# Four graph networks on one core: sweeps in pairs, gates a step ahead, gate moves out of the building, ten of 25 strip groups stored and loaded

## What was changed

- Ranking and sorting: TensorE computes the first layer of the gates of the next group (`gate_hidden`, with ScalarE's `gate_scale`) a step ahead of the second layer of the present one.
- Building: no gate moves; for each block ten of the 25 groups of the one-hot strip by destination are stored to a table `dst_hot`.
- Attention and last network: VectorE makes 15 groups in one instruction; the other ten are loaded from `dst_hot`.
- Sweeps: two sweeps in one block, without a barrier and with the ring going on between them; the second sweep of the first pair waits, tile by tile, for the first one's result.
- `MOVES`: the eight turns of the building go to the sweeps: seven and seven instead of five and five in the first two, five instead of four in each of the other four. Attention keeps 15.

```diff
-MOVES = {"build": (0, 8), "sweep0": (8, 13), "sweep1": (13, 18), "attend": (18, 33), "sweep2": (33, 37), "sweep3": (37, 41),
-         "sweep4": (41, 45), "sweep5": (45, 49)}
+MOVES = {"sweep0": (0, 7), "sweep1": (7, 14), "attend": (14, 29), "sweep2": (29, 34), "sweep3": (34, 39),
+         "sweep4": (39, 44), "sweep5": (44, 49)}
...
+    KEPT = 15
+    dst_hot = dram("dst_hot", (NT, P, (NT2 // GP - KEPT) * P * GP), BF16)
...
-                def turn(i, first, fresh):
+                def turn(i, first, last):
                     for b in range(2):
                         for m in range(2):
-                            n = i * 4 + (2 * b + m)
-                            gate_hidden(pe, gates, n, m, i * 32 + (16 * b + 16), first and b == 0)
-                        if not (first and b == 0):
-                            rank(i if b else i - 1, 1 - b, fresh and not (b and not first))
-                        for m in range(2):
                             gate_out(pe, gates, i * 4 + (2 * b + m), m, first and b == m == 0)
+                            if not (last and b == 1):
+                                gate_hidden(pe, gates, i * 4 + (2 * b + m + 2), m, i * 32 + (16 * b + 32), False)
+                        rank(i, b, first)
...
-                        if with_gates:
-                            gate_hidden(pe, gates, i * 2 + b, b, i * 16 + 16, first)
+                        if with_gates and not (last and b == 1):
+                            gate_hidden(pe, gates, i * 2 + (b + 1), 1 - b, i * 16 + (16 + 16 * b), first and b == 0)
                         sort(i, b, first)
...
                     nc.gpsimd.iota(iota_i[:], pattern=[[1, P], [0, GP]], base=P, channel_multiplier=0).then_inc(pl, 1)
-                    move_gates(pool, "build")
...
                     def step(db, j, first, early):
+                        sp.wait_ge(hots, db + 1)
+                        sp.dma_start(dst_hot[bass.ds(db, 1)].rearrange("a p f -> p (a f)"),
+                                     hot_d[j % 2][:, KEPT:NT2 // GP].rearrange("p g v k -> p (g v k)")).then_inc(hot_out[j % 2], 16)
...
+    def sweep_pair(*jobs):
...
+                    turn(0, 0, True)
+                    for m, job in enumerate(jobs):
+                        if job.tail is not None:
+                            tail_loads(sp, tiles_of[m], job.tail)
+                    for m in range(2):
+                        with sp.Fori(1 - m, NBLK) as i:
+                            turn(m, i, False)
...
+                    def program(m):
+                        def turn(i, bank):
+                            fresh = isinstance(i, int) and i == 0
+                            for kb in range(NBLK):
+                                if m == 1 and fresh and follows:
+                                    pe.wait_ge(ready, kb + 1)
+                                swept(m, i, kb, bank)
+                                if kb == 1 and not (m == 0 and fresh):
+                                    product(*((m - 1, NBLK - 1) if fresh else (m, i - 1)))
+                        alternating(pe, m, turn)
+                    program(0)
+                    program(1)
+                    product(1, NBLK - 1)
...
                 def _(pool):
-                    move_gates(pool, f"sweep{n}")
+                    for m in range(2):
+                        move_gates(pool, f"sweep{n0 + m}")
...
                             if after:
                                 if u == 4:
-                                    hots_of(i, J + 2, slice(0, 12))
-                                if u == 6:
-                                    hots_of(i, J + 2, slice(12, NT2 // GP))
+                                    hots_of(i, J + 2, slice(0, KEPT))
...
+                            if u == 5 and not final:
+                                if J > 0:
+                                    sp.wait_ge(scat, chunk(i, J))
+                                strip(i, J + 1)
...
                                 if u == 2:
-                                    spread(i, J + 1, slice(0, 12), J == 0)
-                                if u == 4:
-                                    spread(i, J + 1, slice(12, NT2 // GP), J == 0)
+                                    spread(i, J + 1, slice(0, KEPT), J == 0)
```

More of the change, by code:

```diff
@@ L636, in take, with turn @@
                     copy.then_inc(taken, 1)
-                def turn(i, first, seconds):
+                def turn(i, first, last, seconds):
                     for b in range(2):
[L640 to L643, removed]
                         for m in range(2):
@@ L646, in turn @@
                             gate_store(act, gates, n, m, n, i * 32 + 16 * b, first and b == 0)
[L647 to L651, removed]
+                            if not (last and b == 1):
+                                gate_scale(act, gates, i * 4 + (2 * b + m + 2), m, False)
+                        take(i, b, seconds[b])
+                for m in range(2):
+                    gate_scale(act, gates, m, m, True)
+                turn(0, True, False, (False, False))
+                turn(1, False, False, (False, True))
+                with act.Fori(2, NCH // 2 - 1) as i:
+                    turn(i, False, False, (True, True))
+                turn(NCH // 2 - 1, False, True, (True, True))
                 for b in range(2):
@@ L744, in sort, with turn @@
                     mm.then_inc(sorted_s, 1)
-                def turn(i, first, with_gates=True):
+                def turn(i, first, with_gates=True, last=False):
                     for b in range(2):
-                        if with_gates:
-                            gate_hidden(pe, gates, i * 2 + b, b, i * 16 + 16, first)
+                        if with_gates and not (last and b == 1):
+                            gate_hidden(pe, gates, i * 2 + (b + 1), 1 - b, i * 16 + (16 + 16 * b), first and b == 0)
                         sort(i, b, first)
@@ L752, in turn @@
                             gate_out(pe, gates, i * 2 + b, b, first and b == 0)
+                gate_hidden(pe, gates, 0, 0, 16, True)
                 turn(0, True)
-                with pe.Fori(1, PAIRS) as i:
+                with pe.Fori(1, PAIRS - 1) as i:
                     turn(i, False)
+                turn(PAIRS - 1, False, last=True)
                 for i in range(PAIRS, NT // 2):
@@ L765, in take, with turn @@
                                    ps_s[:, b, 0:2 * NT].rearrange("p (a k) -> p a k", a=2)).then_inc(taken, 1)
-                def turn(i, first, with_gates=True):
+                def turn(i, first, with_gates=True, last=False):
                     for b in range(2):
-                        if with_gates:
-                            gate_scale(act, gates, i * 2 + b, b, first)
+                        if with_gates and not (last and b == 1):
+                            gate_scale(act, gates, i * 2 + (b + 1), 1 - b, first and b == 0)
                         take(i, b)
@@ L773, in turn @@
                             gate_store(act, gates, i * 2 + b, b, i * 2 + (SG_RANK + b), i * 16, first)
+                gate_scale(act, gates, 0, 0, True)
                 turn(0, True)
-                with act.Fori(1, PAIRS) as i:
+                with act.Fori(1, PAIRS - 1) as i:
                     turn(i, False)
+                turn(PAIRS - 1, False, last=True)
                 for i in range(PAIRS, NT // 2):
@@ L877, in build_blocks @@
             put = [sem(f"m_put{b}") for b in range(2)]
+            hot_out = [sem(f"m_hot_out{b}") for b in range(2)]
             act_units = [u for u in range(UNITS) if u not in ON_DVE]
@@ L1012, in _ @@
                     step(NT - 1, NT - 1, False, False)
+                    for b in range(2):
+                        sp.wait_ge(hot_out[b], 16 * ((NT + 1 - b) // 2))
                     sp.wait_ge(put[0], 32 * 25)
@@ L1435, in _, with sweep_pair_short, base, pieces_of @@
                     move_gates(pool, f"sweep{n}")
-    def sweep_short(n, in_edges, weight, scale, accumulate, tail):
+    def sweep_pair_short(n0, jobs):
         RING = 4
         uses = [len(range(q, NBLK, RING)) for q in range(RING)]
-        tb = n * NBLK
         with ExitStack() as c:
[L1446 to L1460, removed]
+            ring = c.enter_context(nc.sbuf_tensor(f"ring{n0}", [P, RING, NB, BW], BF16))
+            high = c.enter_context(nc.sbuf_tensor(f"high{n0}", [P, BW], F32))
+            low = c.enter_context(nc.sbuf_tensor(f"low{n0}", [P, NB * D], F32))
+            w2 = c.enter_context(nc.sbuf_tensor(f"w2_{n0}", [P, 2, D], F32))
+            tmp = c.enter_context(nc.sbuf_tensor(f"swt{n0}", [P, NB, D], F32))
+            ps_h = c.enter_context(nc.psum_tensor(f"ps_h{n0}", [P, 2, 2, 512], F32))
+            ps_l = c.enter_context(nc.psum_tensor(f"ps_l{n0}", [P, 2, 512], F32))
+            ps_y = c.enter_context(nc.psum_tensor(f"ps_y{n0}", [P, 2, 512], F32))
```

(97 more changed lines are left out.)

117 lines of the change are left out of this document (47 added, 70 removed).

## What the kernel has to compute

```python
edge_index = jnp.stack([src, dst])
h = jnp.maximum(_layernorm(x, axis=-1), 0.0)
x = x + _L0_gnn_ref(h, src, dst, ...)          # twice: D_in^-1/2 A D_out^-1/2 h W + b, relu between
h = jnp.maximum(_layernorm(x, axis=-1), 0.0)
x = x + _L1_gnn_ref(h, src, dst, ...)          # attention: softmax over each node's in-edges, weighted sum
h = jnp.maximum(_layernorm(x, axis=-1), 0.0)
x = x + _L2_gnn_ref(h, edge_index, ...)        # twice: self + 0.5 mean over in-edges + 0.5 mean over out-edges
h = jnp.maximum(_layernorm(x, axis=-1), 0.0)
x = x + _L3_gnn_ref(h, edge_attr_32, ...)      # x_t[src] * gate(edge_attr), summed by dst, layernorm
# in L3:
x_t = _mlp2(x, W1n, b1n, W2n, b2n)
e_t = _mlp2(edge_attr, W1e, b1e, W2e, b2e)     # the gates
msgs = x_t[src] * e_t * dp_scale
aggregated = jax.ops.segment_sum(msgs, dst, num_segments=num_nodes)
```

## The kernel as it stood

| | |
|---|---|
| measured | 5998.64 us, median of 3 runs (5997.0 to 6001.39) |
| profiled execution | 5995.88 us, its span 5994.3 us |
| busy in the span | TensorE 4534.2 us (76%), VectorE 3681.7 (61%), ScalarE 2143.0 (36%), GpSimd 3127.3 (52%) |
| gate moves | 1568 indirect stores, GpSimd 1769.2 us busy |
| ranking | about 113 to 585 us of the span |
| sorting, 700 to 800 us | VectorE 90.59 us busy in 100, TensorE 76.93, DMA share 0.61 |
| building, about 1000 to 1576 us | from 1100 to 1200 us: ScalarE 86.95, VectorE 88.55, GpSimd 86.88 us busy, DMA share 0.79 |
| end of the building | VectorE's last instruction ends at 1576.2 us, GpSimd's last move at 1584.7 us |
| first two sweeps | 1645 to 2189 us; from 1700 to 1800 us TensorE 97.69 us busy, DMA share 1.01 at 368 GB/s |
| last network, 5300 to 5400 us | VectorE 91.67 us busy in 100, TensorE 68.71, GpSimd 79.17, DMA share 0.67 |

### One profiled run, no edit

How to read it: one execution, slowest core, us unless ns; L and a number is a source line. 1 busy time by engine, 2 the same in 40 slices (tenths; PEclk the granted TensorE clock), 3 DMA queues, 4 the chain that set the end, 5 groups by cost and what they waited for, 6 DMA issues and landing times. The chain is left out here.

```text
span 5994.3 us, 148242 instructions
## 1 busy us (share of the span) xinstructions
PE 4534.2 (76%) x58935; PEld 3127.9 (52%) x58935; DVE 3681.7 (61%) x4093; ACT 2143.0 (36%) x5695; POOL 3127.3 (52%) x2864
## 2 busy tenths in 40 slices
PE   1555776877498987988975888858898989767664
PEld 0444665666344453444435887754445445466664
DVE  5777998988611127666658999970011002299997
ACT  0222224888400007888875777740000000100000
POOL 0000002888575727777725887836371736067775
PEclk9666998999798978999997998979997999689998
DMA  5887665877498948888853555529895989366664
GB/s 146 256 254 228 222 227 216 314 309 307 174 368 301 356 165 320 329 327 317 325 197 150 208 207 205 210 86 339 302 363 203 369 301 360 110 212 233 230 230 140
DMA packets 526191, 1516.51 MB, mean 253 GB/s; under 512 B 70918, under 2 KB 382281, under 8 KB 459209
## 3 DMA queue, kind: packets, MB, share of 16 engines
q1 hardware_dynamic: 433226, 1355.76, 62.7%
q0 software_dynamic: 65856, 102.87, 5.1%
q10 hardware_dynamic: 26656, 51.39, 2.3%
HBM read 1084.81 MB, written 425.00 MB: 252 GB/s over the span
## 5 line engine op out<-in xcount | busy, mean ns | idle before, releaser
L211 POOL DMA_INDIRECT gate_b<-mv_rows,mv_idx x1568 | 1769.2, 1128 | 518.1 <-issue 480.4
L3150 POOL TENSOR_TENSOR g_msg<-g_msg 128x455 f32<-128x455 f32 x343 | 543.5, 1595 | 169.5 <-DVE g_msg L2992 169.5
L3117 ACT ACTIVATE g_msg<-g_psg,g_expw 128x64 f32<-128x64 f32 x2401 | 532.8, 363 | 163.7 <-PE g_psg L3063 159.1
L3395 POOL TENSOR_TENSOR q_msg<-q_msg 128x448 f32<-128x448 f32 x343 | 487.0, 1429 | 161.2 <-DVE q_msg L3306 161.2
L1575 DVE COPY high<-ps_h 128x512 f32<-128x512 f32 x42 | 29.0, 691 | 865.3 <-PE ps_l L1526 865.3
L1521 PE MATMUL ps_h<-ring,h 128*128 128x512 bf16 (+1 forms) x2058 | 432.1, 363 | 105.1 <-DMA ring<-adjT_s 83.0
L1562 ACT COPY low<-ps_l 128x448 f32<-128x448 f32 x42 | 22.3, 532 | 1364.4 <-PE ps_l L1526 1364.4
L1521 PE MATMUL ps_h<-ring,other 128*128 128x512 bf16 (+1 forms) x2058 | 431.8, 363 | 68.0 <-DMA ring<-adjT_s 46.7
L841 POOL IOTA f_spare_i<- 128x8 int32 x1 | 0.1, 134 | 915.3 <-POOLq L106 915.3
L196 POOL DMA_DIRECT2D mv_rows<-gate_d x196 | 111.9, 571 | 533.7 <-issue 440.0
L1521 PEld LDWEIGHTS ps_h<-ring,h 128*128 128x128 bf16 x2058 | 194.0, 100 | 326.5 <-issue 144.3
(11 more groups left out here) (396 smaller groups left out, 10669.8 us busy)
## 6 DMA issues: line engine op xcount, KB each, us to landing
ring<-adjT_s SPq DMA_DIRECT2D x196, 1568.0 KB, 9.5
ring<-adj_s SPq DMA_DIRECT2D x98, 1568.0 KB, 9.0
adj_s<-m_strip SPq DMA_DIRECT2D x49, 1568.0 KB
adjT_s<-m_strip SPq DMA_DIRECT2D x49, 1568.0 KB
g_rows<-src_hot SPq DMA_DIRECT2D x49, 1568.0 KB, 10.9
g_rowd<-dloc_d SPq DMA_DIRECT2D x49, 1568.0 KB, 6.7
q_rows<-src_hot SPq DMA_DIRECT2D x49, 1568.0 KB, 6.6
q_gates<-gate_b SPq DMA_DIRECT2D x343, 224.0 KB, 3.2
```

Of the source, the lines that this page charges most:

```text
L211: nc.gpsimd.indirect_dma_start(gate_b, bass.IndirectOffsetOnAxis(ap=mv_idx[:, b, k:k + 1], axis=0), mv_rows[:, b, k * D:(k + 1) * D], None ...
L3117: nc.scalar.activation(msg[:, b, 0, k * C1:k * C1 + D], ps_g[:, b, k * D:(k + 1) * D], ACT.Copy, scale=expw[:, J % 2, n:n + 1])
L3150: nc.gpsimd.tensor_tensor(msg[:, b, 2, :], msg[:, b, 1, :], upper(b, 1), ALU.subtract).then_inc(last, 1)
L3395: nc.gpsimd.tensor_tensor(msg[:, b, 2, :], msg[:, b, 1, :], upper(b, 1), ALU.subtract).then_inc(last, 1)
```

## Expected

Limits by stage: DMA in ranking, VectorE in sorting, attention and last network, GpSimd's moves in the first sweeps. Terms -50 - 20 - 60 - 60 - 8 + 105 - 48 = -141 us gave 5857 us, range 5795 to 5920.

## Timing with the edit

Change in run time: +0.43%.

The changed kernel takes 6031.13 us (median of 5 runs, 6019.75 to 6038.62) against 6001.39 us (5997.0 to 6017.11, 5 runs) for the kernel before beside it: a ratio of 1.0043, interval 1.0023 to 1.0064. It is slower by 0.4%; a gain of 2.4% was forecast. The profiled execution took 6019.75 us, its span 6018.1 us.

A forecast was written before the change was run, and what follows sets the result against it.

The forecast's parts named there:

- Last network, -60 us: Last network: VectorE was 91.67% busy; loading ten groups saves it 1.45 us in each of 49 blocks, counted as -60 us.
- First half of attention: forecast as unchanged: Scores and peaks of attention: the prediction has no term of its own; attention's -60 us comes from loading ten groups.
- Second half of attention, -60 us: Attention's strips: loading ten groups saves VectorE 71 us; with TensorE at 85 and GpSimd at 81, counted as -60 us.
- VectorE sets the pace: Attention and last network: VectorE, busy 98.67 us in 100 and above every other engine, was taken as the limit.
- The rival in the forecast: Ranking stays DMA-limited, attention and last network trade VectorE's time for TensorE and GpSimd waits; about 6050 us, slower given 0.04.
- Ranking, -84 in place of -50 us: Ranking: the early first layer removes VectorE's 3.40 us wait per chunk; 26 chunks give about -50 us.
- a floor that was none: Ranking: with DMA engines 0.88 busy at 252 GB/s, a chunk of 18.5 us can hardly fall below 16.3 us.
- -29 in place of -20 us: Sorting: VectorE is 90% busy, so the early first layer of the gates gives -20 us.
- First two sweeps, +105 us: First pair of sweeps: 14 turns of moves take GpSimd 648 us where sweeps need about 520; +105 us instead of -24.
- Later sweeps, -48 us: Two later pairs of sweeps: joining saves some 24 us each, and ten turns of moves, 463 us, still fit; -48 us.
- Building, -8 us: Building: GpSimd's last move ended 8.5 us after VectorE; without moves -8 us, the stores replacing the moves' traffic.

## Review

### Why the prediction was wrong

The forecast was 5857 us, the sum of -141 us from seven terms; the kernel took 6031 us, and its trace is 24 us longer than the one before. The main cause of the miss is one that the forecast did not consider: **the change moved and altered TensorE's code, and two loops came to stall on the loading of their instructions.** In the last network, where the loop of 1614 instructions was loaded anew in each turn (110 instruction packets in place of 11), this cost 89 us; in the first half of attention, whose own code the change leaves alone, it cost 30 us. With nothing altered but 204 never executed instructions ahead of these two loops, the changed kernel took 5907.7 us, a ratio of 0.984 [0.981, 0.988] to the kernel before: the last network fell from 786.5 to 697.5 us, the first half of attention from 1038.3 to 1006.8 us. So the loading of code turned a gain of 91 us into a loss of 30 us. The forecast had no term for it: it put the first half of attention at nothing and counted in the last network only what VectorE no longer does. The second large cost was forecast: the gate moves added to the first two sweeps, 142 us by a run with the old distribution put back. Together these two outweigh all that the change gains.

Point by point, predicted and measured from the two traces:

| term | predicted, us | measured, us |
|---|---|---|
| ranking | -50 | -84 |
| sorting | -20 | -29 |
| attention | -60 | +21 (first half +30, second half -9) |
| last network | -60 | +29 (-60 with its loop kept loaded) |
| building | -8 | +4 |
| first two sweeps | +105 | +124 |
| four later sweeps | -48 | -41 |

- **Last network, -60 us because VectorE makes 15 of the 25 groups and ten are loaded: the size was right, and what the runs show fits the mechanism; the result was hidden.** With the loop kept loaded the stage took 697.1 and 697.5 us in two kernels, against 757.3 before (752.3 and 747.7 in two that only shift its loop), and a block of nodes 12.6 us against 13.7. No run has VectorE make all 25 groups there again, so that the loaded groups give this gain is argued from the stage as a whole. As the change stands, TensorE stops twice at each turn of the loop, in the turn below 3.55 us right behind the branch back and 2.91 us some 50 instructions on. This line of its timeline (start, duration, matmuls, and in brackets the idle time before and what ended it) is the one to look for; "issue" says that it waited for no engine:

```profile
5321.75 1.30 PE L3404 MATMUL q_psg<-h,q_rows 128*128 128x64 bf16 x21 [3.55 <-issue]
```

  The Trainium skill, page "Runtime: NRT & Kernel Launch", section "Instruction fetch mechanics", says that TensorE holds 128 KiB of instructions, refilled in 16 KiB blocks of 256, and that a taken branch to a target that isn't held stalls until it is fetched. The trace agrees with both the 16 KB packets and the stall at the branch back. The same section says that this memory is only two cache lines, 32 KiB in lines of 16 KiB, and that the cost of a 16 KiB boundary is mostly hidden. The first does not hold for TensorE here, where a loop of 1613 instructions ran with 11 packets in the whole stage. The second does not fit the stop some 50 instructions behind the branch, if that is a boundary.

- **First half of attention: forecast as unchanged, and +30 us.** Its loop, 2458 instructions a turn by the trace, is loaded anew in each turn before and after. What the change altered is where it begins in a block of 256: TensorE stalled a second time some 24 instructions behind the start, 3.59 us in one turn and 4.88 in another. A shift by 228 instructions (28 short of a block) moved this stall to about 50 instructions behind the start, and the stage stayed at 1038.4 us. A shift by 146 put that point some 170 behind the start, and the stall was gone: 1006.8 us, as in the kernel before (1008.5). In six turns of this loop the instruction queue carried 71 packets in the two kernels at 1038 us and 65 in the two at 1007 and 1008.5 us. That the stall is a block which had not yet come when TensorE had used up the first is argued from these three places and packet counts.

- **Second half of attention, -60 us: the step that failed is "VectorE sets the pace".** It was 98.67 us busy in 100, and I took its share for its weight. When it was relieved to 84.97, the stage gained 9 us. With all 25 groups made by VectorE again, and so 98.47 busy, the changed kernel took 780.8 us there and 6034.6 in all, against 775.6 and 6031.1: the loads buy nothing that can be told. The four kernels with the loads took 776 to 788 us in this stage, the four without them 781 to 789. What replaced VectorE's own time can be read in the waits between 3255 and 4005 us (us in total, times, longest):

```profile
POOL g_msg L3200 <- DVE g_msg L3044: 223.1, 244, 19.7
ACT g_msg L3167 <- PE g_psg L3113: 136.4, 136, 3.5
DVE g_msg L3044 <- ACT g_msg L3170: 119.8, 103, 2.6
PEld g_pso L3124 <- POOL g_msg L3200: 87.6, 103, 2.2
```

  The same waits of the kernel before, between 3220 and 3970 us:

```profile
POOL g_msg L3150 <- DVE g_msg L2992: 150.4, 202, 2.7
ACT g_msg L3117 <- PE g_psg L3063: 158.8, 147, 2.9
DVE g_msg L2992 <- ACT g_msg L3120: 15.3, 17, 2.8
PEld g_pso L3074 <- POOL g_msg L3150: 99.7, 150, 1.7
```

  VectorE waits for ScalarE, ScalarE for TensorE, TensorE for GpSimd and GpSimd for VectorE: a ring of engines that hand on messages. Two of these waits grew, that of VectorE from 15.3 to 119.8 us and that of GpSimd from 150.4 to 223.1; the other two shrank a little. TensorE meanwhile was granted a lower clock: between 3300 and 3400 us 0.83 of its full 2.4 GHz on the mean (0.93 before), with the same 1948 matmuls, and in the whole stage 0.86 (0.90 before, and 0.90 with the 25 groups made by VectorE again). It also waited for no engine, as it does where code is loaded, for 26.8 us in this stretch, against 11.1 before and 6.4 with the 25 groups. Which of the ring, the clock and the code holds the stage was not separated. The rival in the forecast, that VectorE's time would be handed to waits in attention, was right for this stage.

- **Ranking, -84 in place of -50 us: the term was under-sized by a floor that was none.** I took the DMA share of 0.88 for a limit of 18.5 x 0.88 = 16.3 us a chunk. The wait of 3.40 us vanished, a chunk fell from 18.6 to 15.3 us, VectorE went to 97.10 us busy in 100, and the DMA engines to 315 GB/s from 252. Sorting went the same way, VectorE at 98.01, and gave -29 in place of -20 us.

- **First two sweeps, +105 us: right in cause, +124 measured.** Fourteen turns of moves at 46.3 us of GpSimd are 648 us, more than the sweeps need. Between 2100 and 2200 us the changed kernel shows nothing but GpSimd (busy us of TensorE's matmuls and weight loads, VectorE, ScalarE, GpSimd; then clock, DMA share, GB/s):

```profile
2100.00:2200.00 100.00, 0.00 (x0) 0.00 (x0) 0.00 (x0) 0.00 (x0) 75.19 (x88) 0.50 0.14 44
```

  With the old distribution of moves put back, the pair of sweeps took 569.5 us in place of 719.5, and the kernel 5888.9 us (ratio 0.981 [0.979, 0.983]). The moves thus cost more than the code loading: 142 us. They were in the forecast, the code was not.

- **Later sweeps, -48 us: right**, -41 measured (-18 and -23 for the two pairs). The first pair shows the same gain once the added moves are gone: 595.4 to 569.5 us, -26.

- **Building, -8 us: wrong sign, a small term**, +4 measured. The wait for GpSimd at its end went, but two blocks of nodes over the end of TensorE's loop rose from 26.6 to 29.3 us, the others staying at 21.6. With 225 unexecuted instructions ahead of this loop the stage took 605.5 us, so its code's place is a part of it too.

The terms as forecast come to -141 us. The misses are +89 (last network's code), +30 (attention's first half), +51 (attention's second half), +12 (building), +19 and +7 (sweeps), -34 and -9 (ranking, sorting), together +165, hence the +24 of the spans.

Open is why the kernel before keeps its last loop loaded wherever it was put: with it shifted by 52 and by 110 instructions the kernel took 6002.7 and 5997.1 us, 11 packets each, as without. The changed kernel's loop was loaded anew at its own place and kept once shifted by 204 or by 460 instructions. Place decides in the changed kernel. Position in a block of 256 instructions does not decide alone: by count the shift of 52 put the loop of before where in a block the changed kernel's begins, and it stayed loaded. What else does is not shown.

### What to carry to other kernels

A change that lengthens or shortens the code ahead of a long unrolled TensorE loop can change that loop's time with nothing in it altered: after such a change, look at the instruction queue's packets by stage and at "issue" waits of TensorE at the turn of the loop before judging the change itself, and try the loop at another place. A busy share of 98% on one engine does not say that relieving it pays when two or three others stand at 80 to 85% beside it, each waiting for another; undoing that part alone tells. Work that is moved off one stage's critical engine must fit in the idle time of the stage that gets it: 14 turns of 46 us did not fit in 520 us.

### What was not expected of the hardware

- The changed kernel's TensorE loop of 1614 instructions was either kept loaded, 11 or 12 packets in a stage, or loaded anew each turn, 110 packets, by its place in the code: 697 against 786 us of the stage, some 7 us at every turn of four blocks. The loop of before, 1613 instructions, stayed loaded at three places.
- A loop of 2458 instructions a turn, loaded anew in each, had a second stall 24 or about 50 instructions behind its start at two places in the code and none once that point lay some 170 behind it: 1038 against 1007 us of the stage.
- A DMA share of 0.88 at 252 GB/s left room for 315 GB/s, shown as a share of 1.03.
- GpSimd's operation on 128x455 elements took 2.73 us where VectorE's strip-making ran beside it, and 0.94 us the next time. In the trace after, the 47 of these operations that lay mostly beside strip-making took 2.72 to 2.73 us each, the ten with VectorE idle 0.94 or 0.95. Timelines of GpSimd, then of VectorE, from 3300 us:

```profile
3300.36 2.73 POOL L3200 TENSOR_TENSOR g_msg<-g_msg 128x455 f32<-128x455 f32 x1 [0.63 <-DVE g_msg L3044]
3303.72 0.94 POOL L3200 TENSOR_TENSOR g_msg<-g_msg 128x455 f32<-128x455 f32 x1 [0.63 <-DVE g_msg L3044]
```

```profile
3300.14 2.15 DVE L3009 TENSOR_TENSOR t_all<-g_iota,ids 128x3840 bf16<-128x3840 bf16 x1
```
